# Output product with weight blocks stationary, and token shares of 1440, 1088, 864 and 704 with narrow edge tiles

**Trace summary.** One profiled execution on the slowest core, in us unless ns is written; L12 is line 12 of the kernel. 1 busy time (PEld: TensorE's weight loads), 2 busy tenths in 40 slices (PEclk: granted clock), 3 DMA queues, 4 the chain that ended last, 5 costly groups with the idle time before them and its releaser, 6 DMA issues.

```text
span 2725.4 us, 38696 instructions; the slowest of 8 cores (2495.5 to 2725.4 us)
## 1 busy us (share of the span) xinstructions
PE 2665.3 (98%) x13126; PEld 1276.4 (47%) x13126; DVE 1075.6 (39%) x1739; ACT 889.1 (33%) x995; POOL 117.4 (4%) x213
## 2 busy tenths in 40 slices
PE   6998999999999999999999999999999999999999
PEld 2643444444455554444444444444434444444444
DVE  1234342433424516666666666666660111101111
ACT  2100000000000027777777777777780000000000
POOL 1000000000000100000000000000000000000000
PEclk9999999999999999999999999999999999999999
DMA  9988275464654791414141423232528767667773
GB/s 160 172 187 184 77 184 105 135 148 101 149 102 104 139 196 29 100 33 90 28 90 30 90 44 77 43 74 51 89 53 205 155 144 148 124 131 150 149 149 70
DMA packets 169486, 305.97 MB, mean 112 GB/s; under 512 B 74656, under 2 KB 103200, under 8 KB 151840
## 3 DMA queue, kind: packets, MB, share of 16 engines
q0 software_dynamic: 43440, 168.90, 35.8%
q1 hardware_dynamic: 125840, 134.45, 17.2%
HBM read 430.24 MB, written 35.65 MB: 171 GB/s over the span
## 4 chain that ended last, share of the span: by engine, by line
PE 87%; DVE 5%; DMA 4%; issue 2%; ACT 1%; DVEq 0%; POOL 0%; ACTq 0%; SPq 0%; POOLq 0%
PE pt L858 24%; PE pt L647 16%; PE pt L665 14%; PE pt L710 10%; PE pt L736 9%; PE pt L802 9%; PE pt L814 2%; DMA xt<-xtok 2%; DVE r_prs L1090 1%; DVE rinv L1111 1%; DMA wk<-wk 1%; DVE r_pq L1098 1%; ACT r_pb L1276 1%; DMA sc_k<-ko 1%; PE pt L864 0%
## 5 line engine op out<-in xcount | busy, mean ns | idle before, releaser
L1276 ACT ACTIVATE r_pb<-pt 128x1024 bf16<-128x1024 f32 (+1 forms) x720 | 722.4, 1012 | 248.1 <-PE pt L736 165.2
L710 PE MATMUL pt<-r_xn,wqb 128*128 128x384 bf16 x2048 | 426.8, 326 | 0.0
L736 PE MATMUL pt<-r_qb,r_kb 128*128 128x512 bf16 x1416 | 423.6, 379 | 2.6 <-ACT r_pb L1276 1.3
L647 PE MATMUL pt<-xr,wk 128*128 128x512 bf16 (+1 forms) x2048 | 420.2, 367 | 4.7 <-DMA wk<-wk 4.7
L802 PE MATMUL pt<-r_pb,r_vb 128*128 128x512 bf16 x1416 | 423.6, 379 | 0.7 <-DVE r_pb L1074 0.7
L665 PE MATMUL pt<-wv,xr 128*128 128x512 bf16 x1920 | 416.8, 379 | 0.2 <-DMA wv<-wv 0.2
L858 PE MATMUL pt<-wr,r_attnT 128*128 128x512 bf16 x1536 | 339.4, 379 | 0.0
L858 PE MATMUL pt<-wr,r_xn 128*128 128x512 bf16 x1536 | 332.8, 379 | 0.0
L1090 DVE TENSOR_TENSOR r_prs<-r_pb 128x1024 bf16<-128x1024 bf16 x336 | 229.2, 682 | 227.4 <-ACT r_pb L1276 208.9
L647 PEld LDWEIGHTS pt<-xr,wk 128*128 128x128 bf16 x2048 | 200.9, 98 | 223.9 <-issue 13.0
L665 PEld LDWEIGHTS pt<-wv,xr 128*128 128x128 bf16 x1920 | 187.8, 98 | 228.1 <-issue 3.4
(11 more groups left out here) (102 smaller groups left out, 1036.8 us busy)
## 6 DMA issues: line engine op xcount, KB each, us to landing
xt<-xtok SPq DMA_DIRECT2D x208, 256.0 KB, 4.1
wqb<-wq POOLq DMA_DIRECT2D x32, 1024.0 KB, 8.4
wr<-kern POOLq DMA_DIRECT2D x32, 1024.0 KB, 9.8
wr<-wo POOLq DMA_DIRECT2D x32, 1024.0 KB, 9.0
xr<-xg POOLq DMA_DIRECT2D x48, 512.0 KB, 9.7
res<-xres SPq DMA_DIRECT2D x48, 256.0 KB, 9.1
out<-res SPq DMA_DIRECT2D x48, 256.0 KB, 6.9
wk<-wk POOLq DMA_DIRECT2D x8, 1024.0 KB, 41.6
```

Source lines behind the costliest of these rows:

```text
L647: mm = t.matmul(bank[:, half, 0:wd], wk[:, q, dc, half * 128:(half + 1) * 128], x_chunk(n)[:, dc % per, :], start=(dc == 0), stop=(dc == 31))
L710: mm = t.matmul(bank[:, 0:nt * 128], wqb[slot][:, dc, :], xn[:, dc, cols(c)], start=(dc == 0), stop=(dc == 31))
L736: mm = t.matmul(p_sc[s % 2][:, k, :], kbuf[z][:, kt * 128:(kt + 1) * 128], qbuf[z][:, i, :, :], start=True, stop=True)
L1276: a.activation(pbuf[:, s % 4, 0:nk, :], p_sc[s % 2][:, 0:nk, :], AF.Exp, scale=SCALE, bias=-SHIFT).then_inc(s_exp, 1)
```

**Old kernel.**

| what | value |
|---|---|
| median of 3 runs | 2738.58 us (2736.31 to 2751.11) |
| profiled execution: its own time / span | 2727.04 us / 2725.4 us, core 7 |
| shortest core of it | 2495.5 us, core 5 |
| TensorE matmul busy in core 7 | 2665.3 us (98%), 13126 matmuls |
| VectorE, ScalarE busy in core 7 | 1075.6 us (39%), 889.1 us (33%) |
| chain that ended last | PE 87%, VectorE 5%, DMA 4% |

**Reference program.**

```python
xn = _layernorm(x, axis=-1)
# _L0_attn_ref: q, k, v = split(xn @ w_qkv.T); rope on q, k; 4 query heads share one k, v
scores = einsum('bhqd,bhkd->bhqk', q, k) * scale            # causal mask, softmax
attn_out = einsum('bso,do->bsd', softmax(scores) @ v, w_o)
# _L0_ffn_ref: one gate row for each 1024 tokens picks A_eff, B_eff (rank 32)
ffn_out = xn @ kernel + bias + (xn @ A_eff.T) @ B_eff.T + (xn @ A_s.T) @ B_s.T
x = x + attn_out + ffn_out
```

**Change tried.** Tokens are shared in units of 32: 1440, 1088, 864 and 704 (before: 1408, 1024, 896 and 768). The key tiles up to the last own token become 12, 20, 27 and 32. A share that begins or ends inside a tile of 128 gets a narrow tile there, of 32, 64 or 96 tokens, with 4 times as many columns in scores, exp, values and row sums. The projections of the queries cut their columns to the share. Role 2's further tiles are in groups of 3, seven of them.

The output is computed transposed: a 128 x 128 weight block is stationary and the own tokens move, in column chunks of at most 512 (role 0: 384, 352 in its first round and 352, 352 in the second; role 1: 384, 352, 352; role 2: 448, 416; role 3: 352, 352). `kern` blocks of the first output rows go ahead of the `wo` blocks. ScalarE evicts with the bias, VectorE adds the residual, and the output is stored transposed. The attention output is kept in columns of tokens.

```diff
-ROLES = ((11, 11), (19, 8), (26, 7), (32, 6))
+ROLES = ((0, 1440), (1440, 2528), (2528, 3392), (3392, 4096))
...
+        self.E = (self.T1 + 127) // 128
+        self.own = []
+        for kt in range(self.T0 // 128, self.E):
+            lo, hi = max(self.T0, 128 * kt), min(self.T1, 128 * kt + 128)
+            self.own.append((kt, lo - 128 * kt, hi - lo))
+        self.N = len(self.own)
...
-        m = (E - 6 + 3) // 4
+        m = 7 if no == 2 else (E - 6 + 3) // 4
...
-        self.rounds = [(0, 6), (6, 11)] if no == 0 else [(0, N)]
+        self.rounds = [(0, 736), (736, self.NT)] if no == 0 else [(0, self.NT)]
+        self.oc = []
+        for a, b in self.rounds:
+            n, units = (b - a + 511) // 512, (b - a) // 32
+            cuts = [a + 32 * ((units * c + n - 1) // n) for c in range(n + 1)]
+            self.oc.append([(cuts[c], cuts[c + 1]) for c in range(n)])
+        self.blocks = []
+        for z in range(len(self.rounds)):
+            lead = 8 // len(self.oc[z])
+            for m in range(2):
+                self.blocks += [(z, b, m) for b in range(lead)]
+            for b in range(lead, 32):
+                self.blocks += [(z, b, 0), (z, b, 1)]
...
-                    mm = t.matmul(bank[:, 0:nt * 128], wqb[slot][:, dc, :], xn[:, dc, cols(c)],
+                    mm = t.matmul(bank[:, 0:wide(c)], wqb[slot][:, dc, :], xn[:, dc, cols(c)],
...
+                n = four(i)
-                    mm = t.matmul(p_sc[s % 2][:, k, :], kbuf[z][:, kt * 128:(kt + 1) * 128], qbuf[z][:, i, :, :],
-                                  start=True, stop=True)
+                    mm = t.matmul(p_sc[s % 2][:, k, 0:n], kbuf[z][:, kt * 128:(kt + 1) * 128],
+                                  qbuf[z][:, 4 * R.o[i]:4 * R.o[i] + n], start=True, stop=True)
...
-                                mm = t.matmul(obank[pos], lhs, wr[R.pslot[w % 4]][:, k, :], start=(dc == 0), stop=False)
+            for w, (z, b, m) in enumerate(R.blocks):
+                t.wait_ge(w_ld[w % 4], 16 * (w // 4 + 1))
+                for dc in range(32):
+                    for c, (a0, a1) in enumerate(R.oc[z]):
...
+                        rhs = attnT[:, dc, a0 - lo:a1 - lo] if m else xn[:, dc, a0:a1]
+                        mm = t.matmul(obank[r % 8][:, 0:a1 - a0], wr[R.pslot[w % 4]][:, dc, :], rhs,
+                                      start=(m == 0 and dc == 0), stop=False)
+                mm.then_inc(s_wfree, 1)
+                if m == 1:
+                    for c, (a0, a1) in enumerate(R.oc[z]):
...
+                        t.matmul(obank[out_no[(z, b, c)] % 8][:, 0:a1 - a0], b96[0:96, 128 * b:128 * b + 128],
+                                 ax96[0:96, a0:a1], start=False, stop=True).then_inc(s_o, 1)
...
+                a.activation(osum[r % 4][:, 0:n], obank[r % 8][:, 0:n], AF.Identity, bias=bias[:, b:b + 1]).then_inc(s_oev, 1)
...
+                v.tensor_tensor(res[r % 8][:, 0:n], osum[r % 4][:, 0:n], res[r % 8][:, 0:n], ALU.add).then_inc(s_out, 1)
...
-                s.dma_start(out=sc_a[tile // N, :, tile % N, :], in_=aout[tile % 2][:]).then_inc(a_st[tile % 2], 16)
+                s.dma_start(out=sc_a[tile // N, :, :, o:o + w],
+                            in_=aout[tile % 2][:, 0:4 * w].rearrange("p (h m) -> p h m", h=4)).then_inc(a_st[tile % 2], 16)
```

More of the change, by code:

```diff
@@ L69, in __init__ @@
         self.C = nch
+        self.ctok = [(self.o[t0], self.o[t0 + nt]) for t0, nt in self.chunks]
+        self.runs = []
+        for t0, nt in self.chunks:
+            runs = []
+            for i in range(t0, t0 + nt):
+                if runs and runs[-1][2] == self.own[i][2]:
+                    runs[-1] = (runs[-1][0], runs[-1][1] + 1, runs[-1][2])
+                else:
+                    runs.append((i, 1, self.own[i][2]))
+            self.runs.append(runs)
         self.steps = []
@@ L198, in build_program @@
     i_wv = inp("wv", [8, 128, 4, KVH * HD])
-    i_wo = inp("wo", [8, 4, 128, 8, CH])
-    i_kern = inp("kern", [8, 4, 128, 8, CH])
-    i_bias = inp("biasT", [128, D])
+    i_wo = inp("wo", [32, 128, 32, 128])
+    i_kern = inp("kern", [32, 128, 32, 128])
+    i_bias = inp("biasT", [128, 32])
     i_aall = inp("aall", [4, 128, 4, 1024])
@@ L329, in rt @@
             return at(f"r{R.no}_{name}", off, shape, dt)
-        top = 8 * KB * N
-        xn = rt("xn", 0, [32, N * 128], BF16)
+        NT = R.NT
+        top = 64 * NT
+        xn = rt("xn", 0, [32, NT], BF16)
         kvsize = 512 * E
@@ L338, in role_programs @@
         qoff = kvoff[1] + kvsize
-        qbuf = [rt(f"qb{i}", qoff + KB * N * i, [N, 4, 128], BF16) for i in range(2)]
-        a96 = rt("a96", qoff, [32, 96], BF16)
-        poff = qoff + 2 * KB * N
+        qbuf = [rt(f"qb{i}", qoff + 8 * NT * i, [4 * NT], BF16) for i in range(2)]
+        a96 = rt("a96", qoff if R.no == 0 else kvoff[0], [32, 96], BF16)
+        poff = qoff + 16 * NT
         pbuf = rt("pb", poff, [4, 2, CH], BF16)
-        prs = rt("prs", poff + 8 * KB, [2, CH], BF16)
-        pq = [rt(f"pq{i}", poff + 10 * KB + KB * i, [CH], BF16) for i in range(2)]
-        assert poff + 12 * KB <= RC
-        nmax = max(b - a for a, b in R.rounds)
[L347 to L352, removed]
+        if R.no == 0:
+            prs = rt("prs", RD + 28 * KB, [2, CH], BF16)
+            pq = [rt("pq0", poff + 8 * KB, [CH], BF16), rt("pq1", RD + 17 * KB, [CH], BF16)]
+            assert poff + 9 * KB <= RC
+        else:
+            prs = rt("prs", poff + 8 * KB, [2, CH], BF16)
+            pq = [rt(f"pq{i}", poff + 10 * KB + KB * i, [CH], BF16) for i in range(2)]
+            assert poff + 12 * KB <= RC
+        nmax = max(b - a for a, b in R.rounds)
+        attnT = rt("attnT", top, [32, nmax], BF16)
+        assert top + 64 * nmax <= RC + 8 * KB
+        own_m = rt("own_m", RD + 2 * KB, [NT], BF16)
+        own_r = rt("own_r", RD + 2 * KB + 2 * NT, [NT], BF16)
+        csq = rt("csq", RD, [2, NT], BF16)
+        ax96 = rt("ax96", RD + 10 * KB, [NT], BF16)
         def x_chunk(n):
@@ L360, in cols, with wide, four @@
         def cols(c):
-            t0, nt = R.chunks[c]
-            return slice(t0 * 128, (t0 + nt) * 128)
+            return slice(R.ctok[c][0], R.ctok[c][1])
+        def wide(c):
+            return R.ctok[c][1] - R.ctok[c][0]
+        def four(tile):
+            return 4 * R.own[tile % N][2]
         def gpsimd_prog(g):
@@ L497, in shuffle @@
                     s.wait_ge(s_sc, ST * (h - 1))
[L498 to L502, removed]
+                for i, n, w in R.runs[c]:
+                    o, oq = R.o[i], R.o[i] - R.ctok[c][0]
+                    for hd in range(2):
+                        for half in range(2):
+                            s.dma_start(out=qbuf[z][64 * half:64 * half + 64, 4 * o:4 * (o + n * w)].rearrange(
+                                            "p (a h m) -> p a h m", a=n, h=4)[:, :, 2 * pr + hd, :],
+                                        in_=qeo[pi % 2][64 * hd:64 * hd + 64, half, oq:oq + n * w].rearrange(
+                                            "p (a m) -> p a m", a=n)).then_inc(q_sh[z][c][pr], 16)
             def store_a(tile):
                 s.wait_ge(s_norm, tile + 1)
-                s.dma_start(out=sc_a[tile // N, :, tile % N, :], in_=aout[tile % 2][:]).then_inc(a_st[tile % 2], 16)
+                o, w = R.o[tile % N], R.own[tile % N][2]
+                s.dma_start(out=sc_a[tile // N, :, :, o:o + w],
+                            in_=aout[tile % 2][:, 0:4 * w].rearrange("p (h m) -> p h m", h=4)).then_inc(a_st[tile % 2], 16)
             s.wait_ge(s_pass, R.NP)
@@ L542, in load_res @@
             def load_res(r):
-                z, oc, tile = R.outs[r]
+                z, b, c = R.outs[r]
+                lo, hi = R.oc[z][c]
                 if r >= 8:
                     s.wait_ge(o_st[r % 8], 16 * (r // 8))
[L546 to L562, removed]
+                s.dma_start(out=res[r % 8][:, 0:hi - lo], in_=i_xo[b // 4, :, b % 4, lo:hi]).then_inc(res_ld[r % 8], 16)
             nout = len(R.outs)
@@ L568, in sync_prog @@
                     load_res(r + 5)
-                z, oc, tile = R.outs[r]
+                z, b, c = R.outs[r]
+                lo, hi = R.oc[z][c]
                 s.wait_ge(s_out, r + 1)
[L571 to L579, removed]
+                s.dma_start(out=o_out[128 * b:128 * b + 128, lo:hi], in_=res[r % 8][:, 0:hi - lo]).then_inc(o_st[r % 8], 16)
+                if r + 1 < nout and R.outs[r + 1][0] > z:
+                    s.wait_ge(s_o, r + 1)
+                    for k in range(KVH):
+                        load_at(z + 1, k)
             for z in range(8):
@@ L633, in spread_own @@
                     t.wait_ge(s_oc, k - 1)
-                nt = R.chunks[k % C][1]
-                t.matmul(pt[3][:, k % 2, 0:nt * 128], onesf[:], diag[k % 2][:, 0:nt, :], start=True, stop=True
-                         ).then_inc(s_ob, 1)
+                n = wide(k % C)
```

(154 more changed lines are left out.)

93 lines of the change are left out of this document (40 added, 53 removed).

**Effect.** Change in run time: +0.45%.

Over 17 runs each the changed kernel took 2753.69 us in the median and the kernel before 2740.62 us. The ratio is 1.0045, with a 95% interval of 1.0031 to 1.0058: slower by about half a per cent. The profiled execution took 2751.3 us. Some executions of either kernel ran several per cent longer, with the cores of one die at a lower granted clock; the ratios and their intervals leave them out.

What follows compares the result with a forecast made beforehand. TensorE's matmul columns per role were taken to set the end. Role 0, about 95 us longer, would be slowest near 2690; with the median 11 us above the profiled execution, about 2700 us, between 2655 and 2737.

Steps and rivals of the forecast that it cites:

- The output product by matmul columns: Output stage: time follows matmul columns, 352 columns at 0.150 us; role 3's 674 us becomes 624.
- turning the product round wins nothing by itself: Output stage: the transposed product gains nothing alone; it only lets the tokens be cut finer.
- Role 0 near 2690 and the slowest: Role 0, 32 tokens more: key tile +28, queries +14, narrow tile +18, output +38, about +95; slowest role.
- the way to a loss: Role 0: the reload in short rows and the narrow tile's waits add 40 us beyond the matmuls, time 2740 us.
- The 11 us put between the profiled execution and the median: Whole kernel: the runs' median was 11 us above the profiled execution, which gives about 2700 us.
- Role 2 near 2660: Role 2: key tile +28, groups +5, queries -13, output -32, attention +5, ending near 2660 us.
- attention +5: Role 2's attention stage: 5 us longer with the new share.
- Role 3 near 2596: Role 3, 64 tokens fewer: output 674 to 624, queries 27 less, attention 46 less, row sums 6; ends near 2596 us.
- Role 1 near 2671: Role 1, 64 tokens more: key tile +28, queries +32, attention and row sums +50, output 962 against 898; near 2671 us.
- every role's stages follow one another with the matmuls back to back: All roles: TensorE sets the end, so what matters is the number of matmul columns each role gets.

**Why the prediction was wrong.**

The forecast was 2700 us, faster by 1.4%; the change made the kernel slower by 0.45% (2753.69 against 2740.62 us, ratio 1.0045, interval 1.0031 to 1.0058). The main cause is one the matmul count could not show: in role 2, with 864 tokens and 96 instead of 82 attention steps per head, VectorE's rotations of the next head's queries fell onto the steps in which it takes the reciprocals for a finished tile. Its sums for TensorE's row-sum matmuls then came late, and TensorE waited three times in each of seven heads, 2.06 to 2.73 us each, with part of the time after twelve of these 21 waits granted at 1.2 instead of 2.4 GHz. With those rotations done three steps later, and nothing else moved, role 2 (core 2) fell from 2748 to 2692 us and the kernel took 2708.36 us, ratio 0.9900 (0.9876 to 0.9924) to the kernel before.

Point by point:

- **The output product by matmul columns: right.** Matmuls of 352 columns were put at 0.150 us and took 0.149. The stage fell by 52 us in role 3 (50 forecast) and by 27 in role 2 (32), and rose by 64 in role 1 (64) and 30 in role 0 (38). That turning the product round wins nothing by itself was right too: with the product turned round and the old shares kept the last stage took 681.5 us against 678.1.
- **Role 0 near 2690 and the slowest: right in size, wrong in rank.** It took 2699 us in core 0. Its reload of attention output between the two output rounds, named as the way to a loss, showed no idle time. The 11 us put between the profiled execution and the median were 2.4.
- **Role 2 near 2660: wrong by 88 us, and this decides.** The step that failed is "attention +5", where only the columns of its matmuls were counted and VectorE's part was put at nothing; the stage went from 1013 to 1113 us. The rotations that met the reciprocals account for 56 to 58 us: so much did cores 2 and 6 gain when those rotations were moved alone. Put onto the reciprocals in the kernel before, with its whole tiles, the rotations made attention only 20 us longer; that the shorter steps of the new share make up the difference was not tried alone. A further 9 to 13 us is a new wait: the low-rank rows were put on the buffers of the rotated queries, so that clearing them waits for DMA copies and holds up VectorE for 14 us, once; with the rows at an address of their own again and nothing else changed, cores 2 and 6 gained this much. Both together brought role 2 to 2680 us. Its attention is then still 29 us longer than before, with 32 us more of waits for the row sums (39.7 against 7.2), most of them at the changes of head, where the narrow tiles lie, and in the last head; what makes these was not tried. The miss would have been larger but for luck: keys and values with the further key tile were put at 33 us more and took 12.
- **Role 3 near 2596: 59 us too low.** Queries and attention were to save 79 us together and saved 28. The narrow tile halves its matmuls, but TensorE's idle time before the row sums rose from 20 to 51 us, 13 of it the clearing, and the first scores waited 14.7 us for the copies of the queries. Keys and values, with no more tiles than before, ended 12 us later in core 3; 9 of it is one wait for VectorE near the start, 14.6 against 5.5 us, which varies from run to run (5.7 to 16.5 us in role 3 with the new shares). These are read from the trace; of them the clearing alone was tried, and without it cores 3 and 7 fell by 18 and 24 us.
- **Role 1 near 2671: 28 us too low.** Its extra key tile was put at 28 us, and the stage of keys and values grew by 52: a new wait of 15.2 us for query weights ends it, and the wait for VectorE near the start is 9 us longer in core 1 (15.5 against 6.2). The clearing stalled VectorE there too, by 14.4 us, and TensorE once for 16.7 us behind it.
- **The step behind it all: "every role's stages follow one another with the matmuls back to back".** It held in the kernel before within 7.2 us of waits for the row sums in role 2's attention, and within 20.3 us, in 28 pieces, in role 3's. After the change they were 90.1 and 51.2 us. The forecast took the attention as a stage where only matmuls count, and did not lay the new step numbers over the places of VectorE's work.

**What to carry to other kernels.**

When a change alters the number of steps of a pipelined stage, lay out again where each periodic side job of the helping engines falls: jobs that were apart can meet, and an engine that is 37% busy can still hold up one that is 95% busy (VectorE and TensorE in the slowest core here). Count the columns for the engine that bounds the stage, but look for the longest lump in the order of the others, against the slack of the buffers between them. A buffer moved onto another one's addresses brings that one's DMA into the order of whatever engine first writes it; here that held VectorE up for 14.25 us.

**What was not expected of the hardware.**

Waits of 2.06 to 2.73 us on TensorE, with the engine busy 9.8 to 10 of 10 us in the windows before those of the second head, were followed by stretches at the lower clock in twelve cases of 21: windows of 12 us around these waits had a granted clock of 0.86, the other nine 1.00. In the second head, for one, the clock stayed 1.00 at the first wait and was 0.86 at the second and the third. Over seven heads that made the loss larger than the waits: with these rotations moved, 36 us of waits went, the clock was 1.00 from 880 to 1780 us, and the stage was 57 us shorter.
